# First attention and first experts: the norming of seven units inside the last unit, and norm, gate and experts in one block

## The chip, the cores and the metric

The kernel runs on one core of one Trainium2 chip. The metric is the device time of one execution in microseconds; the profile is one execution taken by the hardware profiler.

## The reference

Two gated cross-attention layers with feed-forward parts, over x of 1024 tokens x 128 and a context of 6404 keys x 96. What the change touches is layer 0:

```
h    = layernorm(x)
q, k, v = h @ Wq, ctx @ Wk, ctx @ Wv            # 16 heads of 8, 6404 keys
x    = x + tanh(g_xattn[0]) * (softmax(q k^T / sqrt(8)) v) @ Wo
h    = layernorm(x)
logits = h @ gate_w                             # 8 experts, the best two, softmax of their logits
y    = sum_e combine[t, e] * (gelu(h @ w1[e] + b1[e]) @ w2[e] + b2[e])
x    = x + tanh(g_ffn[0]) * y
```

Layer 1 then attends to the same context with 8 heads of 64, for which the context rows are centred on the mean of the unmasked keys; a causal self-attention and a capped expert layer follow.

## The kernel before

The program is a row of blocks. In a block each engine has a queue of instructions written out by hand, and waits on semaphores; all engines meet at a block's end, where `Mem.close` has SP clear the semaphores of the block's pool.

`attention0_block` (L567) works through 8 units. A unit is a group of four heads and one half of the tokens (512), and runs over 51 key tiles of 128 keys. In each tile TensorE makes two pairs of score matmuls (L674), ScalarE two exponentials of 128x1024 (L808), and TensorE weighs the values with them in four matmuls (L686), one tile behind. The eight `bank` buffers of PSUM are split: four for the scores, three (`mp`) for the maxima of the next unit (L662 on TensorE, L774 on VectorE), one for the result `acc`. Rows 32j to 32j+7 of `acc` are head j's sums, row 32j+8 its sum of exponentials. The maxima are spread over the steps of the units before, and are finished before the last unit starts. ScalarE's `keep` (L787) copies `acc` to `Oraw` at each unit's end.

`project_block` (L829) loads its constants and the output weights `wox`, picks the sums of all units out of `Oraw` (L874), takes one reciprocal (L893), spreads it over the rows of each unit (L881), multiplies (L896), projects (L886) and adds to x (L903). It also loads the context rows `ctx_sb`, 2.4 MB.

`norm_block` is a layer norm with its transposes; `gate_block` loads the gate's weights, makes the logits (L939) and the weights `comb` of the two chosen experts.

`experts0_block` (L983) loads all experts' weights. For each expert TensorE makes four chunks of the hidden layer (L1076, PSUM double-buffered), ScalarE the Gelu (L1108), TensorE the down projection (L1065), VectorE `acc += yp * comb` (L1144). The first down projection starts after expert 1's chunks. Beside this VectorE centres the context rows: times the mask (L1121), sum over the keys (L1123), minus the mean (L1134), times the mask again (L1149), each over 128x4896 elements; from expert `FIRST_E` = 3 on TensorE transposes them (L1056), a chunk behind each chunk of the hidden layer.

Of the kernel before, what the change touches and what calls it, by code (L numbers as in the profile page):

```python
# [566 lines left out]
def attention0_block(nc, A, T):  # L567
# [50 lines left out]
    zer = m.sem("a0_zeros")  # L618

# [22 lines left out]
    with nc.Block() as block:  # L642
        @block.tensor
        def _(pe):
# [45 lines left out]

            def first_maxima(n):
# [48 lines left out]
        @block.vector  # L740
        def _(dve):
            nc.vector.memset(zeros[:], 0.0).then_inc(zer, 1)
            for n, (x, c) in enumerate(FIRST):
                m2 = upto[:, x, :, :]
                if not ROUNDED[c]:
                    dve.wait_ge(fscored, n + 1)
                    nc.vector.tensor_reduce(fmax[:, x, :, c // 4], bank[:, 2 * (n % 4):2 * (n % 4) + 2, 0:MF], AX.X, ALU.max).then_inc(freduced, 1)
# [17 lines left out]
            for k, (u, n, w) in enumerate(JOBS):  # L765
# [10 lines left out]
                if k == last_of[u]:  # L776
# [4 lines left out]
                                            negate=True).then_inc(negm_ready, 1)  # L781

        @block.scalar
        def _(act):
# [27 lines left out]
            keep(NU0 - 1)  # L812

        @block.sync
        def _(sp):
# [3 lines left out]
            for u in range(NU0):  # L819
                g, f = u // 2, u % 2  # L820
                sp.wait_ge(negmT_ready, u + 1)
                for i, base in enumerate(BASE):
                    for b in range(2):
                        sp.dma_start(Q2[base:base + 1, 2 * g + b, f * HALF:(f + 1) * HALF],
                                     negmT[8 * i + 4 * b:8 * i + 4 * b + 4, u % 2, :]).then_inc(shift_ready[u % 2], 16)
    m.close()


def project_block(nc, tag, A, T, Oraw, wo, out, base, factor, ctx_sb=None):  # L829
# [19 lines left out]
    with nc.Block() as block:  # L849
        @block.sync  # L850
        def _(sp):
# [6 lines left out]
            if ctx_sb is not None:  # L858
                sp.wait_ge(zeroed, 2)
                sp.dma_start(ctx_sb[:, 0:KF, :], A["ctx"][0, 0:KF * P, :].rearrange("(p t) d -> p t d", t=KF)).then_inc(T["ctx_loaded"], 16)  # L860
                sp.dma_start(ctx_sb[0:TAIL, KF, :], A["ctx"][0, KF * P:CTX, :]).then_inc(T["ctx_loaded"], 16)

        @block.gpsimd
        def _(pool):
            nc.gpsimd.memset(wox[:], 0.0).then_inc(zeroed, 1)
            if ctx_sb is not None:
                nc.gpsimd.memset(ctx_sb[:, KF, :], 0.0).then_inc(zeroed, 1)
# [23 lines left out]
        def _(dve):  # L891
# [5 lines left out]
            for f in range(2):  # L897
                dve.wait_ge(projected, f + 1)
                o, b, y = out[:, 4 * f:4 * f + 4, :], base[:, 4 * f:4 * f + 4, :], yp[:, f, :, :]
                if factor is None:  # L900
                    nc.vector.tensor_tensor(o, y, b, ALU.add)
                else:
                    nc.vector.scalar_tensor_tensor(out=o, in0=y, scalar=factor, in1=b, op0=ALU.mult, op1=ALU.add)  # L903
    m.close()


def gate_block(nc, tag, A, T, xT, gate_w, comb):


    E = 8  # L910
    m = Mem(nc)
    gw = m.sb(f"{tag}_gw", [P, E])
    L = m.sb(f"{tag}_L", [P, NT, E])
    top = m.sb(f"{tag}_top", [P, NT, 8])
    idx = m.sb(f"{tag}_idx", [P, NT, 8], U32)
    idf = m.sb(f"{tag}_idf", [P, NT, 8])
    w = m.sb(f"{tag}_w", [P, NT, 2])
    one = m.sb(f"{tag}_one", [P, 2, NT, E])
    dif = m.sb(f"{tag}_dif", [P, NT])
    ex = m.sb(f"{tag}_ex", [P, NT])  # L920
    den = m.sb(f"{tag}_den", [P, NT])
    lp = m.ps(f"{tag}_lp", [P, NT, HALF // NT])[:, :, 0:E]
    loaded = m.sem(f"{tag}_loaded")
    logits = m.sem(f"{tag}_logits")
    own = m.sem(f"{tag}_vector_chain")
    dif_ready = m.sem(f"{tag}_dif_ready")
    ex_ready = m.sem(f"{tag}_ex_ready")
    iota = T["iota8"]
    with nc.Block() as block:
        @block.sync  # L930
        def _(sp):
            sp.dma_start(gw[:], gate_w).then_inc(loaded, 16)
            sp.dma_start(iota[:], A["iota8"].partition_broadcast(P)).then_inc(loaded, 16)

        @block.tensor
        def _(pe):
            pe.wait_ge(loaded, 32)
            for i in range(NT):
                last = nc.tensor.matmul(lp[:, i, :], xT[:, i * P:(i + 1) * P], gw[:], start=True, stop=True)  # L939
            last.then_inc(logits, 1)  # L940

        @block.scalar
        def _(act):
            act.wait_ge(dif_ready, 1)
            nc.scalar.activation(ex[:], dif[:], ACT.Exp).then_inc(ex_ready, 1)

        @block.vector
        def _(dve):
            chain = Chain(dve, own)
            dve.wait_ge(logits, 1)  # L950
            dve.wait_ge(loaded, 32)
            chain.link(nc.vector.tensor_copy(L[:], lp[:]))
            for i in range(NT):
                last = nc.vector.max(top[:, i, :], L[:, i, :])
            chain.link(last)
            nc.vector.tensor_tensor(dif[:], top[:, :, 1], top[:, :, 0], ALU.subtract).then_inc(dif_ready, 1)
            for i in range(NT):
                last = nc.vector.max_index(idx[:, i, :], top[:, i, :], L[:, i, :])
            chain.link(last)
            chain.link(nc.vector.tensor_copy(idf[:], idx[:]))  # L960
            last = pick_experts(nc, one, iota, idf)
            chain.link(last)
            dve.wait_ge(ex_ready, 1)
            chain.link(nc.vector.tensor_scalar(den[:], ex[:], 1.0, None, ALU.add))
            chain.link(nc.vector.reciprocal(w[:, :, 0], den[:]))
            chain.link(nc.vector.tensor_tensor(w[:, :, 1], ex[:], w[:, :, 0], ALU.mult))
            for k in range(2):
                last = nc.vector.tensor_tensor(one[:, k], one[:, k], w[:, :, k].unsqueeze(2).broadcast_to([P, NT, E]), ALU.mult)
            chain.link(last)
            nc.vector.tensor_tensor(comb[:], one[:, 0, :, :], one[:, 1, :, :], ALU.add)  # L970
    m.close()
# [11 lines left out]
def experts0_block(nc, A, T, xT, comb, ctx_sb):  # L983

    tag, E, b1, b2, w1, w2 = "e0", 8, A["L0_ffn_b1"], A["L0_ffn_b2"], A["L0_ffn_w1"], A["L0_ffn_w2"]
# [3 lines left out]
    W1 = m.sb(f"{tag}_w1", [P, E, F])  # L989
    W2 = m.sb(f"{tag}_w2", [P, E, C, D])  # L990
    hT = m.sb(f"{tag}_hT", [P, 2, C, N])
    acc = m.sb(f"{tag}_acc", [P, NT, D])
    b1r = m.sb(f"{tag}_b1r", [E * C, P])
    b1T = m.sb(f"{tag}_b1T", [P, E * C])
    b2s = m.sb(f"{tag}_b2s", [E, D])
    combT = m.sb(f"{tag}_combT", [E, N])
    hp = m.ps(f"{tag}_hp", [P, 2, 2, HALF])
    yp = m.ps(f"{tag}_yp", [P, 2, 4, D])
    bp = m.ps(f"{tag}_bp", [P, 2, HALF])
    loaded = [m.sem(f"{tag}_w_loaded{e}") for e in range(E)]  # L1000
    bl = m.sem(f"{tag}_b_loaded")
# [9 lines left out]
    own = m.sem(f"{tag}_vector_chain")  # L1011
    cen = m.sb("ctx1_centred", [P, KT, CD])
# [19 lines left out]
    with nc.Block() as block:  # L1032
        @block.sync
        def _(sp):
            sp.dma_start(b1r[:], b1.rearrange("e (c p) -> (e c) p", p=P)).then_inc(bl, 16)
            sp.dma_start(b2s[:], b2).then_inc(bl, 16)
            for e in range(E):
                sp.dma_start(W1[:, e, :], w1[e]).then_inc(loaded[e], 16)
                sp.dma_start(W2[:, e, :, :], w2[e].rearrange("(c p) n -> p c n", p=P)).then_inc(loaded[e], 16)

        @block.gpsimd
        def _(pool):
            nc.gpsimd.memset(ones[:], 1.0).then_inc(onesr, 1)

        @block.tensor
        def _(pe):
            pe.wait_ge(bl, 32)
            nc.tensor.transpose(bp[:, 0, 0:E * C], b1r[:], T["ident"][0:E * C, 0:E * C]).then_inc(b1t, 1)

# [9 lines left out]
            def down(e):  # L1059
                pe.wait_ge(acted, C * (e + 1))  # L1060
                for b in range(2):
                    pe.wait_ge(added, 2 * e + b + 1)
                    for i in range(4 * b, 4 * b + 4):
                        for c in range(C):
                            last = nc.tensor.matmul(yp[:, b, i - 4 * b, :], hT[:, e % 2, c, i * P:(i + 1) * P],  # L1065
                                                    W2[:, e, c, :], start=(c == 0), stop=(c == C - 1))
                    last.then_inc(downed, 1)

            for e in range(E):
                pe.wait_ge(loaded[e], 32)  # L1070
                for c in range(C):
# [3 lines left out]
                    for hf in range(2):  # L1075
                        last = nc.tensor.matmul(hp[:, n % 2, hf, :], W1[:, e, c * P:(c + 1) * P],  # L1076
# [4 lines left out]
                if e == 0:  # L1081
                    pe.wait_ge(b1c, 1)
                    for i in range(NT):
                        last = nc.tensor.transpose(bp[0:E, i // 4, (i % 4) * P:(i % 4 + 1) * P], comb[:, i, :], T["ident"][:])
                    last.then_inc(cbt, 1)
                    pe.wait_ge(cbc, 1)
                    for i in range(NT):
                        last = nc.tensor.matmul(yp[:, i // 4, i % 4, :], combT[:, i * P:(i + 1) * P], b2s[:], start=True, stop=True)
                    last.then_inc(biased, 1)
                    pe.wait_ge(totalled, 1)  # L1090
                    pe.wait_ge(onesr, 1)
# [20 lines left out]
        def _(dve):  # L1112
            chain = Chain(dve, own)

# [5 lines left out]
            dve.wait_ge(T["ctx_loaded"], 32)  # L1120
            chain.link(nc.vector.tensor_tensor(cen[:], ctx_sb[:], keys, ALU.mult))  # L1121
# [1336 lines left out]
```

## Time and profile before

| | |
|---|---|
| median of three runs | 2934.38 us (2923.63 to 2938.26) |
| profiled execution | 2935.29 us, its span 2933.5 us |
| mean granted TensorE clock | 0.92 |
| TensorE busy | 2546.3 us, 87% |
| VectorE busy | 2273.2 us, 77% |
| ScalarE busy | 1612.3 us, 55% |
| GpSimd busy | 81.1 us, 3% |
| last unit of the first attention | about 1083 to 1181.5 us |
| from there to the first expert matmul | 1181.5 to 1238.8 us |
| experts of layer 0 | 1238.8 to about 1368.5 us |

A busy share is the time in which an engine had an instruction running. The granted clock is the share of TensorE's full 2.4 GHz: 1.00 is 2.4 GHz, 0.50 is 1.2 GHz. A float matmul stands in the rows as two passes.

### The profile page before, as it was taken

The numbers are of one execution on the slowest core, as the hardware profiler recorded it, in microseconds if no ns is written. First come the engines' busy times: TensorE is split into PE (matmuls) and PEld (weight loads), VectorE is DVE, ScalarE is ACT, GpSimd is POOL, SyncE is SP. The second block draws the span as 40 slices with busy tenths as digits, with TensorE's granted clock in tenths as the row PEclk, the third lists the DMA queues.
The fourth block names the chain that finished last, engine by engine and source line by source line (L and its number), as shares of the span: only waits on it lengthen the run. The fifth ranks groups of instructions, "written<-read, shape, count | busy, mean of one in ns | idle before, by whom it ended". The sixth has DMA issues, their size and how long they took to land. (4 is left out here: it accounts for less than half of the span.)

```text
span 2933.5 us, 38836 instructions
## 1 busy us (share of the span) xinstructions
PE 2546.3 (87%) x15356; PEld 899.4 (31%) x15356; DVE 2273.2 (77%) x2842; ACT 1612.3 (55%) x1776; POOL 81.1 (3%) x125
## 2 busy tenths in 40 slices
PE   5678988888989888597999999999999999857876
PEld 3111111111111111265333333333433343332234
DVE  4899999899999960443689999898989896556438
ACT  3867777777777789232544444444444444434522
POOL 3000000000000000000000000000000000020000
PEclk8589999999999999798999999999999999967878
DMA  7400000000000000200310000000000000020000
GB/s 176 109 1 1 1 1 1 1 1 1 1 1 1 1 1 1 89 14 7 133 41 1 1 27 24 4 23 28 1 4 23 28 1 8 4 68 1 1 10 8
DMA packets 38732, 62.30 MB, mean 21 GB/s; under 512 B 7863, under 2 KB 27810, under 8 KB 37048
## 3 DMA queue, kind: packets, MB, share of 16 engines
q1 hardware_dynamic: 34632, 44.78, 5.2%
q0 software_dynamic: 2816, 14.03, 1.6%
q8 instruction: 123, 2.02, 0.3%
q10 hardware_dynamic: 1104, 1.00, 0.1%
q14 instruction: 57, 0.47, 0.1%
HBM read 41.33 MB, written 18.38 MB: 20 GB/s over the span
## 5 line engine op out<-in xcount | busy, mean ns | idle before, releaser
L808 ACT ACTIVATE probs<-bank 128x1024 f32<-128x1024 f32 (+1 forms) x816 | 788.2, 1021 | 235.2 <-PE bank L674 234.2
L774 DVE TENSOR_REDUCE cmax<-bank 128x1 f32<-128x493 f32 (+1 forms) x973 | 844.3, 920 | 65.0 <-PE bank L662 41.2
L1754 ACT ACTIVATE probs<-scores,pen 128x1024 f32<-128x1024 f32 (+1 forms) x408 | 454.7, 1114 | 520.8 <-PE scores L1569 495.5
L1664 DVE TENSOR_REDUCE cmax<-maxps 128x2 f32<-128x986 f32 (+1 forms) x563 | 499.0, 910 | 43.1 <-PE maxps L1549 41.4
L1683 DVE TENSOR_TENSOR sums<-sums,probs 128x1024 f32<-128x1024 f32 (+1 forms) x400 | 487.0, 1218 | 55.0 <-ACT probs L1754 52.1
L662 PE MATMUL bank<-K,Q 50*128 50x493 bf16 x1456 | 386.0, 384 | 87.6 <-DVE cmax L774 76.1
L1584 PE MATMUL scores<-probs,Vs 128*64 128x512 f32 (+1 forms) x1632 | 445.8, 625 | 0.9 <-ACT probs L1754 0.8
L686 PE MATMUL bank<-probs,V 128*9 128x512 f32 (+1 forms) x3264 | 437.5, 609 | 5.7 <-ACT Oraw L787 5.1
L674 PE MATMUL bank<-Q,K 50*128 50x512 bf16 (+1 forms) x1632 | 358.6, 387 | 11.2 <-ACT probs L808 8.0
L662 PEld LDWEIGHTS bank<-K,Q 50*128 50x128 bf16 x1456 | 94.5, 93 | 574.1 <-DVE cmax L774 551.1
L1566 PE MATMUL scores<-qH,kH 64*128 64x512 f32 x816 | 237.4, 543 | 2.7 <-DMA shift<-negmT 2.7
L1549 PE MATMUL maxps<-k,q 64*128 64x493 bf16 x832 | 222.3, 379 | 16.3 <-DVE cmax L1664 13.0
L1566 PE MATMUL scores<-qL,kH 64*128 64x512 f32 x816 | 185.1, 400 | 0.0
L1566 PE MATMUL scores<-qH,kL 64*128 64x512 f32 x816 | 185.0, 399 | 0.0
L1569 PE MATMUL scores<-shift,ones 64*128 64x512 bf16 x816 | 183.5, 396 | 0.0
L1549 PEld LDWEIGHTS maxps<-k,q 64*128 64x128 bf16 x832 | 61.8, 94 | 311.6 <-DVE cmax L1664 175.2
L674 PEld LDWEIGHTS bank<-Q,K 50*128 50x128 bf16 (+1 forms) x1632 | 91.7, 94 | 131.5 <-ACT probs L808 118.5
L1584 PEld LDWEIGHTS scores<-probs,Vs 128*64 128x64 f32 (+1 forms) x1632 | 82.0, 136 | 130.8 <-issue 128.3
L893 DVE RECIPROCAL o_inv<-o_sums 128x512 f32<-128x512 f32 x2 | 6.7, 3358 | 141.7 <-PE o_sums L874 141.7
L1566 PEld LDWEIGHTS scores<-qH,kH 64*128 64x128 f32 x816 | 83.8, 193 | 100.1 <-issue 85.7
L2301 ACT ACTIVATE probs<-scores 128x1024 f32<-128x1024 f32 (+3 forms) x96 | 74.6, 811 | 69.1 <-PE scores L2186 53.8
L1566 PEld LDWEIGHTS scores<-qL,kH 64*128 64x128 f32 x816 | 99.1, 189 | 10.9
(305 smaller groups left out, 2120.7 us busy)
## 6 DMA issues: line engine op xcount, KB each, us to landing
v_dram<-probs SPq DMA_DIRECT2D x12, 768.0 KB, 3.9
K<-k_parts_dram SPq DMA_DIRECT2D x36, 200.1 KB
Vs<-v_dram POOLq DMA_DIRECT2D x3, 1664.0 KB, 6.8
Vs<-v_dram POOLq DMA_DIRECT2D x3, 1600.0 KB, 6.7
e_w<-in_L_ffn_w SPq DMA_DIRECT2D x16, 256.0 KB, 6.0
ctx_sb<-in_ctx SPq DMA_DIRECT2D x1, 2400.0 KB
ctx_sb<-in_ctx SPq DMA_DIRECT2D x12, 192.0 KB, 3.7
k_parts_dram<-k_parts SPq DMA_DIRECT2D x6, 384.0 KB, 8.1
```

Source lines behind the costliest of these rows:

```text
L662: ins = nc.tensor.matmul(mp[:, bank_of(k) + n - n0, 0:MW], Q2[r, 2 * g + b, q0:q0 + P], K2[r, 2 * g + b, k0:k0 + MW], start=True, stop=True)
L674: ins = nc.tensor.matmul(sp2[0:kn, n % 2, i, :], K2[r, pr, t * P:t * P + kn], Q2[r, pr, q0:q0 + HALF], start=True, stop=True)
L686: ins = nc.tensor.matmul(acc[32 * j:32 * j + VW, :], V[0:kn, t, 4 * (u // 2) + j, :], probs[0:kn, T0 % 2, j, :], start=(t == 0), stop=(t = ...
L774: nc.vector.tensor_reduce(cmax[:, u % 2, n:n + w], mp[:, bank_of(k):bank_of(k) + w, 0:MW], AX.X, ALU.max).then_inc(maxed, 1)
L808: nc.scalar.activation(probs[0:kn, T0 % 2, 2 * b:2 * b + 2, :], sp2[0:kn, n % 2, :, :], ACT.Exp, scale=scale).then_inc(probs_ready, 1)
L1549: ins = nc.tensor.matmul(mp[:, b + n - n0, 0:MW], q16[r, p, q0:q0 + P], k16[r, k0:k0 + MW], start=True, stop=True)
L1566: nc.tensor.matmul(sp2[:, T0 % 2, i, :], c[r, k], x[r, p, q], start=(n == 0), stop=False)
L1569: ins = nc.tensor.matmul(sp2[:, T0 % 2, i, :], ones1[r, :], shift1[r, u % 2, :], start=False, stop=True)
L1584: ins = nc.tensor.matmul(acc[HD1 * i:HD1 * i + HD1, :], Vs[0:kn, t, HD1 * i:HD1 * i + HD1], probs[0:kn, T0 % PROBS, i, :], start=(t == 0), ...
L1664: nc.vector.tensor_reduce(cmax[:, u % 2, n:n + w], mp[:, b:b + w, 0:MW], AX.X, ALU.max).then_inc(maxed, 1)
L1683: ins = nc.vector.tensor_tensor(sums[0:kn], sums[0:kn], pr, ALU.add)
L1754: nc.scalar.activation(probs[0:kn, T0 % PROBS, :, :], sp2[0:kn, T0 % 2, :, :], ACT.Exp, bias=T["pen"][0:kn, 1, t:t + 1], scale=scale).then ...
```

## The change

In the last unit (7) of the first attention, behind key tiles 4, 7, ..., 22, TensorE spreads the sums of one finished unit each with one matmul by a constant `sel`, and VectorE takes the reciprocal and multiplies. Behind tiles 34 to 37 it projects the first half of the tokens. The last unit is normed and the second half projected at the block's end, in two halves of 256 tokens. SP fetches `sel`, `wox`, the gate's weights, the biases and expert 0's weights in this block. `project_block` is left for the self-attention. Norm and gate move into `experts0_block`, whose SP queue fetches expert 1's weights, then the context rows, then the other experts. GpSimd makes the three elementwise passes over the context rows. The sum over the keys comes after the bias product and is cut in four; the bias product moves behind expert 1's chunks, the mean's matmul behind expert 2's, and the transposes of centred rows start at expert 4.

```diff
+    NORM_AT = {4 + 3 * u: u for u in range(U7)}
+    PROJECT_AT = 34
...
+            def project(f, i):
...
+                for g in range(NG):
+                    ins = nc.tensor.matmul(into, Oraw[:, 2 * g + f, i * P:(i + 1) * P], wox[:, g, :],
+                                           start=(g == 0), stop=(g == NG - 1))
...
+            def last_unit(t):
...
+                if t in NORM_AT:
+                    v = NORM_AT[t]
+                    if v == 0:
+                        pe.wait_ge(maxed, len(JOBS))
+                        pe.wait_ge(wloaded, 16 * (1 + GH))
+                    pe.wait_ge(acc_free, v + 1)
+                    if v >= 2:
+                        pe.wait_ge(normed, v - 1)
+                    nc.tensor.matmul(mp[:, v % 2, :], sel[:], Oraw[:, v, :], start=True, stop=True).then_inc(spread, 1)
+                i = t - PROJECT_AT
+                if 0 <= i < 4:
+                    if i == 0:
+                        pe.wait_ge(normed, U7)
+                    project(0, i)
...
                 done = max_jobs(done, 3 * T0 + 3)
+                if u == U7:
+                    last_unit(t)
             weigh(TILES - 1)
+            for h in range(2):
+                pe.wait_ge(kept_last, h + 1)
+                q = slice(256 * h, 256 * h + 256)
+                nc.tensor.matmul(mp[:, h, 0:256], sel[:], Oraw[:, U7, q], start=True, stop=True).then_inc(spread, 1)
+            for h in range(2):
+                pe.wait_ge(normed, U7 + h + 1)
+                for i in range(2 * h, 2 * h + 2):
+                    project(1, i)
...
+            def norm(v, q, b, n):
...
+                chain.link(nc.vector.reciprocal(inv[:, q], mp[:, b, 0:q.stop - q.start]))
+                nc.vector.tensor_tensor(Oraw[:, v, q], Oraw[:, v, q], inv[:, q], ALU.mult).then_inc(normed, 1)
...
+            for v in range(U7):
+                norm(v, slice(0, HALF), v % 2, v)
+            join(slice(0, 4), 1, mp[:, 2, :])
+            for h in range(2):
+                norm(U7, slice(256 * h, 256 * h + 256), h, U7 + h)
+            join(slice(4, 6), 2, acc)
+            join(slice(6, 8), 3, mp[:, 2, :])
...
-            keep(NU0 - 1)
+            act.wait_ge(weighed, TILES)
+            for h in range(2):
+                nc.scalar.activation(Oraw[:, U7, 256 * h:256 * h + 256], acc[:, 256 * h:256 * h + 256], ACT.Copy).then_inc(kept_last, 1)
...
+            sp.wait_ge(wzeroed, 1)
+            sp.dma_start(sel[:], A["sel"]).then_inc(wloaded, 16)
+            for j in range(GH):
+                sp.dma_start(wox[32 * j:32 * j + HD0, :, :],
+                             A["L0_xattn_Wo"].rearrange("(g j d) n -> j d g n", j=GH, d=HD0)[j]).then_inc(wloaded, 16)
...
-    FIRST_E = 3
+    FIRST_E, TOTAL_E, SPREAD_E = 4, 1, 2
...
+            for e in range(1, E):
+                if e == 2:
+                    sp.wait_ge(zeroed, 1)
+                    sp.dma_start(ctx_sb[:, 0:KF, :], A["ctx"][0, 0:KF * P, :].rearrange("(p t) d -> p t d", t=KF)).then_inc(ctx_loaded, 16)
...
+            pool.wait_ge(ctx_loaded, 32)
+            nc.gpsimd.tensor_tensor(cen[:], ctx_sb[:], keys, ALU.mult).then_inc(masked, 1)
+            pool.wait_ge(averaged, 1)
+            nc.gpsimd.tensor_tensor(cen[:], ctx_sb[:], mean[:].unsqueeze(1).broadcast_to([P, KT, CD]), ALU.subtract).then_inc(averaged, 1)
+            pool.wait_ge(averaged, 2)
+            nc.gpsimd.tensor_tensor(cen[:], cen[:], keys, ALU.mult).then_inc(centred, 1)
...
+            act.wait_ge(dif_ready, 1)
+            nc.scalar.activation(ex[:], dif[:], ACT.Exp).then_inc(ex_ready, 1)
             act.wait_ge(b1c, 1)
             for e in range(E):
                 for c in range(C):
...
-            chain.link(nc.vector.tensor_tensor(cen[:], ctx_sb[:], keys, ALU.mult))
-            nc.vector.tensor_reduce(total[:, CD:CD + 1], mask, AX.X, ALU.add)
-            chain.link(nc.vector.tensor_reduce(total[:, 0:CD], cen[:].rearrange("p t d -> p d t"), AX.X, ALU.add))
```

## Rows read from the trace of the kernel before

**Rows 1.** Page, busy time of the engines over the span.

```profile
PE 2546.3 (87%) x15356; PEld 899.4 (31%) x15356; DVE 2273.2 (77%) x2842; ACT 1612.3 (55%) x1776; POOL 81.1 (3%) x125
```

**Rows 2.** Timeline, last unit: start, length, engine, line, operation, count, idle before.

```profile
1124.51 55.90 ACT L808 ACTIVATE probs<-bank 128x1024 f32<-128x1024 f32 x59
...
1125.91 1.05 PE L686 MATMUL bank<-probs,V 128*9 128x512 f32 x8
...
1127.54 0.39 PE L674 MATMUL bank<-Q,K 50*128 50x512 bf16 x2 [0.26 <-ACT probs L808]
```

**Rows 3.** Timeline, end of the attention and `project_block`.

```profile
1180.46 1.04 PE L686 MATMUL bank<-probs,V 4*9 4x512 f32 x8 [0.56 <-ACT probs L808]
1181.57 0.60 ACT L787 ACTIVATE Oraw<-bank 128x512 f32<-128x512 f32 x1 [1.16 <-PE bank L686]
...
1189.36 3.34 PE L874 MATMUL o_sums<-Oraw,o_pick 128*32 128x512 f32 x16 [7.85 <-DMA o_wox<-in_L_xattn_Wo]
...
1192.77 3.36 DVE L893 RECIPROCAL o_inv<-o_sums 128x512 f32<-128x512 f32 x1 [117.94 <-PE o_sums L874]
...
1196.19 9.12 PE L881 MATMUL o_rp<-o_inv,o_spreader 128*128 128x512 f32 x16 [3.49 <-DVE o_inv L893]
...
1206.08 7.41 PE L886 MATMUL o_yp<-o_wox,Oraw 128*128 128x128 f32 x64 [0.78 <-DVE Oraw L896]
...
1213.53 0.75 DVE L903 SCALAR_TENSOR_TENSOR x<-o_yp,tg,x 128x512 f32<-128x512 f32 x1 [2.82 <-PE o_yp L886]
```

**Rows 4.** Timeline, norm and gate.

```profile
1215.74 1.64 DVE L131 BATCH_NORM_STATS2 ln_stats<-x 128x6 f32<-128x128 f32 x8 [1.45 <-PEq L102]
...
1221.49 0.60 ACT L166 ACTIVATE xT<-ln_tp 128x512 f32<-128x512 f32 x1 [0.43 <-PE ln_tp L158]
...
1225.90 3.58 PE L939 MATMUL g_lp<-g_gw,xT 128*128 128x8 f32 x16 [4.45 <-DMA iota<-in_iota]
...
1230.45 0.17 DVE L956 TENSOR_TENSOR g_dif<-g_top 128x8 f32<-128x8 f32 x1
...
1233.42 0.22 DVE L970 TENSOR_TENSOR comb<-g_one 128x64 f32<-128x64 f32 x1
```

**Rows 5.** Timeline, experts.

```profile
1238.76 6.02 PE L1076 MATMUL e_hp<-xT,e_w 128*128 128x512 f32 x8 [2.17 <-DMA e_w<-in_L_ffn_w]
...
1239.88 8.50 DVE L1123 TENSOR_REDUCE ctx_total<-ctx_centred 128x96 f32<-128x4896 f32 x1
...
1242.63 1.28 ACT L1108 ACT_TABLE_LOAD   x1 [5.80 <-PE e_hp L1076]
...
1250.97 2.05 PE L1088 MATMUL e_yp<-e_b2s,e_combT 8*128 8x128 f32 x16 [1.30 <-DVE e_combT L1126]
...
1253.24 8.76 PE L1076 MATMUL e_hp<-xT,e_w 128*128 128x512 f32 x16
...
1261.84 7.31 PE L1065 MATMUL e_yp<-e_w,e_hT 128*128 128x128 f32 x64
...
1268.98 7.03 PE L1076 MATMUL e_hp<-xT,e_w 128*128 128x512 f32 x16
```

**Rows 6.** GpSimd's groups and timeline; L2013 alone, then beside GpSimd: ns min/median/max.

```profile
L1773 POOL CAST k<-kH 128x512 bf16<-128x512 f32 x48 | 29.6, 616 | 777.8 <-ACT kH L1710 777.8
...
2604.13 1.47 POOL L1910 COPY queries_by_token<-queries_by_token 128x512 bf16<-128x512 bf16 x2 [26.82 <-ACT queries_by_token L1961]
...
L2013 DVE TENSOR_TENSOR rope_terms<-qkv,cos_sin x5: 417/418/424, 2599.7 to 2601.8; 128x256 f32<-128x256 f32 x5
...
L2013 DVE TENSOR_TENSOR rope_terms<-qkv,cos_sin x8: 413/621/832, 2604.0 to 2608.6; 128x256 f32<-128x256 f32 x8
```

**Rows 7.** Windows: length, PE, PEld, DVE, ACT, POOL busy, PEclk, DMA share, GB/s.

```profile
1185.00:1190.00 5.00, 0.64 (x4) 0.20 (x8) 0.00 (x0) 0.00 (x0) 0.00 (x0) 0.50 0.95 327
1196.20:1199.00 2.80, 2.80 (x4) 1.15 (x4) 0.69 (x1) 0.00 (x0) 0.00 (x0) 0.50 0.00 0
1253.00:1257.00 4.00, 4.00 (x8) 1.79 (x8) 3.84 (x6) 0.50 (x1) 0.00 (x0) 0.59 0.00 0
```

More of the change, by code:

```diff
@@ L618, in attention0_block @@
     zer = m.sem("a0_zeros")
+    x, sel, wox = T["x"], T["sel0"], T["wox0"]
+    inv = m.sb("inv0", [P, HALF])
+    wzeroed = m.sem("a0_wox_zeroed")
+    wloaded = m.sem("a0_wox_loaded")
+    spread = m.sem("a0_sums_spread")
+    normed = m.sem("a0_normed")
+    projected = m.sem("a0_projected")
+    kept_last = m.sem("a0_last_kept")
+    own = m.sem("a0_vector_chain")
+    U7 = NU0 - 1
+    NORM_AT = {4 + 3 * u: u for u in range(U7)}
+    PROJECT_AT = 34
     def key_tile(t):
@@ L781, in _, with join @@
                                             negate=True).then_inc(negm_ready, 1)
+            chain = Chain(dve, own)
+            def norm(v, q, b, n):
+                dve.wait_ge(spread, n + 1)
+                if n >= 1:
+                    dve.wait_ge(normed, n)
+                chain.link(nc.vector.reciprocal(inv[:, q], mp[:, b, 0:q.stop - q.start]))
+                nc.vector.tensor_tensor(Oraw[:, v, q], Oraw[:, v, q], inv[:, q], ALU.mult).then_inc(normed, 1)
+            def join(i, n, bank):
+                dve.wait_ge(projected, n)
+                w = P * (i.stop - i.start)
+                nc.vector.scalar_tensor_tensor(out=x[:, i, :], in0=bank[:, 0:w].rearrange("p (i d) -> p i d", d=D),
+                                               scalar=T["tg"][:, 0:1], in1=x[:, i, :], op0=ALU.mult, op1=ALU.add)
+            for v in range(U7):
[5 more added lines that the diff above has]
+            join(slice(6, 8), 3, mp[:, 2, :])
         @block.scalar
@@ L899, in _ @@
                 o, b, y = out[:, 4 * f:4 * f + 4, :], base[:, 4 * f:4 * f + 4, :], yp[:, f, :, :]
[L900 to L970, printed above, removed]
@@ L971, in gate_block @@
+                nc.vector.tensor_tensor(o, y, b, ALU.add)
     m.close()
@@ L999, in experts0_block @@
     bp = m.ps(f"{tag}_bp", [P, 2, HALF])
-    loaded = [m.sem(f"{tag}_w_loaded{e}") for e in range(E)]
-    bl = m.sem(f"{tag}_b_loaded")
+    tp = hp[:, 1, :, :].rearrange("p a (i d) -> p (a i) d", d=D)
+    lp = bp[:, 1, :].rearrange("p (i e) -> p i e", i=NT)[:, :, 0:E]
+    loaded = [T["e0_first_loaded"]] + [m.sem(f"{tag}_w_loaded{e}") for e in range(1, E)]
+    var_ready = m.sem("ln1_var_ready")
+    std_ready = m.sem("ln1_std_ready")
+    tile_ready = m.sem("ln1_tile_ready")
+    ntransposed = m.sem("ln1_transposed")
+    xT_ready = m.sem("ln1_xT_ready")
+    logits = m.sem("g0_logits")
+    dif_ready = m.sem("g0_dif_ready")
+    ex_ready = m.sem("g0_ex_ready")
+    comb_ready = m.sem("g0_comb_ready")
     upped = m.sem(f"{tag}_upped")
@@ L1075, in _ @@
                     for hf in range(2):
[L1076 removed]
+                        last = nc.tensor.matmul(hp[:, n % 2, hf, :], W1[e][:, c * P:(c + 1) * P],
                                                 xT[:, hf * HALF:(hf + 1) * HALF], start=True, stop=True)
@@ L1113, in _ @@
             chain = Chain(dve, own)
+            for i in range(NT):
+                last = nc.vector.bn_stats(stats[:, i, :], x[:, i, :])
+            chain.link(last)
+            for i in range(NT):
+                last = nc.vector.bn_aggr(mv[:, i, :], stats[:, i, :])
+            chain.link(last)
+            nc.vector.tensor_scalar(var[:], mv[:, :, 1], EPS_LN, None, ALU.add).then_inc(var_ready, 1)
+            dve.wait_ge(std_ready, 1)
+            chain.link(nc.vector.reciprocal(rstd[:], std[:]))
+            for i in range(NT):
+                nc.vector.tensor_scalar(xn[:, i, :], x[:, i, :], mv[:, i, 0:1], rstd[:, i:i + 1],
+                                        ALU.subtract, ALU.mult).then_inc(tile_ready, 1)
+            dve.wait_ge(logits, 1)
+            chain.link(nc.vector.tensor_copy(L[:], lp[:]))
+            for i in range(NT):
+                last = nc.vector.max(top[:, i, :], L[:, i, :])
+            chain.link(last)
+            nc.vector.tensor_tensor(dif[:], top[:, :, 1], top[:, :, 0], ALU.subtract).then_inc(dif_ready, 1)
+            for i in range(NT):
+                last = nc.vector.max_index(idx[:, i, :], top[:, i, :], L[:, i, :])
+            chain.link(last)
+            chain.link(nc.vector.tensor_copy(idf[:], idx[:]))
+            chain.link(pick_experts(nc, one, iota, idf))
+            dve.wait_ge(ex_ready, 1)
+            chain.link(nc.vector.tensor_scalar(den[:], ex[:], 1.0, None, ALU.add))
+            chain.link(nc.vector.reciprocal(w[:, :, 0], den[:]))
+            chain.link(nc.vector.tensor_tensor(w[:, :, 1], ex[:], w[:, :, 0], ALU.mult))
+            for k in range(2):
+                last = nc.vector.tensor_tensor(onew[:, k], one[:, k], w[:, :, k].unsqueeze(2).broadcast_to([P, NT, E]), ALU.mult)
+            chain.link(last)
+            nc.vector.tensor_tensor(comb[:], onew[:, 0, :, :], onew[:, 1, :, :], ALU.add).then_inc(comb_ready, 1)
             def keep_centred(k):
@@ L1129, in _ @@
                 nc.vector.tensor_copy(acc[:, 4 * b:4 * b + 4, :], yp[:, b, :, :]).then_inc(added, 1)
-            dve.wait_ge(spread, 1)
-            chain.link(nc.vector.tensor_scalar(count[:, 0:1], bp[:, 0, CD:CD + 1], 1.0, None, ALU.max))
-            chain.link(nc.vector.reciprocal(count[:, 1:2], count[:, 0:1]))
-            chain.link(nc.vector.tensor_scalar(mean[:], bp[:, 0, 0:CD], count[:, 1:2], None, ALU.mult))
-            chain.link(nc.vector.tensor_tensor(cen[:], ctx_sb[:], mean[:].unsqueeze(1).broadcast_to([P, KT, CD]), ALU.subtract))
+            dve.wait_ge(masked, 1)
+            nc.vector.tensor_reduce(total[:, CD:CD + 1], mask, AX.X, ALU.add)
+            for q in range(4):
+                d = slice(q * CD // 4, (q + 1) * CD // 4)
+                last = nc.vector.tensor_reduce(total[:, d], cen[:, :, d].rearrange("p t d -> p d t"), AX.X, ALU.add)
+            last.then_inc(totalled, 1)
             for e in range(E):
@@ L1147, in _ @@
                     last.then_inc(added, 1)
-                if e == 0:
-                    nc.vector.tensor_tensor(cen[:], cen[:], keys, ALU.mult).then_inc(centred, 1)
+                if e == TOTAL_E:
+                    dve.wait_ge(spread, 1)
+                    chain.link(nc.vector.tensor_scalar(count[:, 0:1], bp[:, 0, CD:CD + 1], 1.0, None, ALU.max))
+                    chain.link(nc.vector.reciprocal(count[:, 1:2], count[:, 0:1]))
+                    nc.vector.tensor_scalar(mean[:], bp[:, 0, 0:CD], count[:, 1:2], None, ALU.mult).then_inc(averaged, 1)
             dve.wait_ge(added, 2 * E + 2)
-            nc.vector.scalar_tensor_tensor(out=T["x"][:], in0=acc[:], scalar=T["tg"][:, 2:3], in1=T["x"][:], op0=ALU.mult, op1=ALU.add)
+            nc.vector.scalar_tensor_tensor(out=x[:], in0=acc[:], scalar=T["tg"][:, 2:3], in1=x[:], op0=ALU.mult, op1=ALU.add)
     m.close()
@@ L2413, in constants @@
             sumspread[32 * (u % 4) + r, u, 32 * j:32 * j + 32] = 1.0
+    sel = np.zeros((P, P), np.float32)
+    for j in range(GH):
+        sel[32 * j + HD0, 32 * j:32 * j + 32] = 1.0
     later = np.triu(np.full((P, P), -BIG, np.float32), 1)
```

126 lines of the change are left out of this document (83 added, 43 removed).

## The prediction

> **What bounds the kernel now.** I read the views in this order: the page, the timeline around the end of the first attention, the windows for clock and DMA, and the rows for single operations.
>
> The page gives a span of 2933.5 us and TensorE as the busiest engine [rows 1]. The change touches only the last unit of the first attention and what follows up to the second norm.
>
> In the last unit the bound is ScalarE: 59 exponentials stand back to back in 55.9 us, 0.947 us each, so a key tile takes 1.89 us [rows 2]. TensorE has little left in it. A pair of scores follows an exponential's end, then eight weighing passes hold TensorE 1.05 us, and the next pair of scores ends as the next exponential is due [rows 2]. So whatever is put behind a weighing delays the next exponential, almost one for one. VectorE has nothing to do in this unit: its next instruction is the reciprocal at 1192.77, idle for 117.9 us before it [rows 3].
>
> From the last weighing (end 1181.50) to the first expert matmul (1238.76) it is a chain, 57.3 us, in which each engine waits for another: loads (TensorE waits 7.85 us), picked sums, reciprocal, eight spreads (9.12 us), 64 passes of projection (7.41 us), norm, loads for the gate, gate, loads for the experts [rows 3, 4]. Then experts are TensorE's: 7.0 us up, 7.3 down, 14.0 for each [rows 5].
>
> **The change, part by part.** I count to one landmark, the start of the first down projection, at 1261.84 [rows 5], and then what comes after it.
>
> *Last unit.* Seven spreads and four projection steps are added to TensorE. A spread is two passes of 128x512, 7.03/16 = 0.44 us each at full clock [rows 5]; 7 x 0.88 = 6.2. A projection step is eight passes of 7.41/64 = 0.116 us, 0.93; four are 3.7 [rows 3]. Sum 9.9. Slack in the tile is a few hundredths on the tightest path (the score of 1127.54 waited 0.26 us for ScalarE [rows 2]); I take 0 of it. If half of the work fell into slack, 5 would be the cost: the bounds are 5 and 11, with waits. The reciprocal (3.36 us for 512 columns) and the multiply (0.69) fit the three tiles, 5.7 us, between spreads; VectorE is free. The loads (one 64 KB, four of 16 KB, and the weights) go to SP's queue behind the last shift rows, where nothing waits until the next block. So the last weighing ends at 1191.4.
>
> *Behind the last weighing.* Copy of half the unit 0.4 (the whole is 0.60), spread of 256 columns 0.7, reciprocal 1.75, multiply 0.43, the second half's reciprocal and multiply 2.2: 5.7 us. The projection of the second half, 32 passes, starts at 3.5 and takes 3.7 fast, or 7.4 at the lower clock. TensorE idled just before, and after 3.5 us of such idling its spreads ran at granted clock 0.50, the lower level [rows 3, 7]. Join 0.45. That makes 8.2 to 10.5. Block end and start: 1.46 us between the old join (end 1214.28) and the norm [rows 3, 4]; I take 1.9, two clears with more semaphores. The norm starts 11.5 us after the weighing, at 1202.9, against 1215.74.
>
> *Norm and gate.* The last xT copy ends 6.35 us after the norm's start, the 16 passes of logits take 3.58 [rows 4]. They no longer wait 3.8 us for loads: end at +9.9. The first two expert chunks follow at once (four passes each, at 0.43): +13.4. The gate's difference is ready 1.1 us after the logits. ScalarE then loads the Exp table, does ex, loads the Gelu table (1.28 us each [rows 5]) and finishes the first Gelu at about +15.0; chunks 2 and 3 end at +18.5. comb is ready 4.1 us after the logits [rows 4], at +14. Its transposes 1 us, expert 1 up 7.0 (8.76 before, at clock 0.59 [rows 5, 7]), bias 2.05, copy 0.7: the down projection starts at +29.3, which is 1232.2. Against 1261.84 this gives 29.6 us. The copy of combT (old wait 1.30 us) now hides behind expert 1. The sum over the keys, 8.5 us on VectorE [rows 5], hides behind down(0) and expert 2.
>
> *GpSimd.* Three passes of 128x4896 with two operands in SBUF move from VectorE to GpSimd. No row shows such a pass. The nearest is its cast of 512 columns with one input, 616 ns, 1.2 ns for an element [rows 6]: 5.9 us if a second operand is free, 11.8 if it doubles the cost. I take 11, near the upper end, as two reads are added. The Trainium skill (GPSIMD Engine Reference, section 3.1) has 4497 ns for 2048 elements of such an add; by it one pass would be 10.7 us, an estimate.
>
> The subtraction starts when the mean is there, 1.9 us after down(1) ends. Both passes end 1.9 + 2 x 11 + 0.3 = 24.2 us after it. TensorE wants the centred rows after one more expert and one chunk, 14.0 + 1.75 = 15.8. So it stalls 8.4 us in expert 4, and behind such an idle stretch it runs for some 4 us at the lower clock, 2 us more. Cost 10.4, plus 0.5 for the spread. Bounds: 0 at 5.9 us a pass, 12 at 11.8.
>
> *A lock at the gate.* The first pass (rows times mask) starts when the rows of ctx have landed. They are issued at +0.9 behind 0.5 MB of weights; at 327 GB/s [rows 7] and 2 us to first data, 3.0 MB land at about +10 to +11. The gate's difference is due at +11.0. It is a VectorE operation with two inputs in SBUF, and beside GpSimd's copies such operations grew: 128x256 took 417 to 424 ns alone and up to 832 with them, each of these waiting for a GpSimd copy of about 0.75 us to end [rows 6]. I read this as one of them waiting for the whole instruction of the other. So the difference waits until about +21. ex, both tables and the Gelus queue behind it on ScalarE; chunk 2 starts at +25 in place of +15, its eight passes partly at the lower clock: 12 us lost. Where the difference slips past before the rows land, the expert masks are caught instead; comb comes at about +24 in place of +14, TensorE waits 5 us, with the clock 7.5 us lost. The Trainium skill (SBUF — State Buffer, section "SBUF: two separate sides") says the same, that this port pair is an exclusive lock held for the whole instruction; the trace agrees, with 832 against 418 ns.
>
> *Sum.* 29.6 - 10.9 = 18.7 without the lock; 6.7 or 11.2 with it. I take 9. The profiled execution took 2935.3 (span 2933.5 and 1.8 around it), the median of the runs is 2934.4, one less. So 2935.3 - 9 - about 0.9 is 2925.5.
>
> **Rivals.** *No lock at the gate:* the rows land after comb, or the port is shared. For it: the sums put landing and difference within 1 us of each other; against it the 832 ns. It gives 18.7: 2915.7. *Fast GpSimd:* 5.9 us a pass. The cast's rate speaks for it, two operands against it. The stall in expert 4 goes (+10.4) and the lock shrinks by 5: 9 + 15.4 is 24: 2910. *Slow GpSimd:* this ends on the other side. Each us more a pass costs two in expert 4 and one at the gate. From 9 us of gain, 14 us a pass is break-even, and by 19 us (3.9 ns for an element) the time is 2934.4 + 15 = 2949.5. For it: the mask is read by a broadcast, and no row shows one; against it: even the copies held up by VectorE took 1.5 ns. *The moved work is hidden:* if TensorE's slack took the spreads, 5 us more gain, 2920.5; this is inside the range.
>
> **How the numbers follow.** Chances: the lock case 0.65, no lock 0.17, fast GpSimd 0.1, slow GpSimd 0.08. The lock case has its own range, 2916 to 2933. The range 2907 to 2937 takes in the three other than the slow one. 0.5% is 14.7 us, about what a measurement of this kernel tells from no change. Faster than 2919.7: 0.14 of no lock, 0.1 of fast GpSimd, and 0.17 of the lock case, 0.41. Slower than 2949: 0.07. The rest, 0.52, is within.
>
> **What would show it.** Exponentials of the last unit with eleven gaps of 0.8 to 0.9 us. A norm start about 13 us earlier. GpSimd's three passes of some 11 us. A VectorE subtraction or comparison in the gate that lasts as long as the first of them. A TensorE wait of 8 us in expert 4 for GpSimd. The forecast is wrong if the passes take under 8 us, if no gate operation is held, or if the exponentials stay gapless.

## The result, and the profile after

The changed kernel takes 2921.78 us (median of 20 runs, 2917.17 to 2925.71) against 2934.17 us before; ratio 0.9963, 95% interval 0.9954 to 0.9973. By the ratio it is 11 us faster (8 to 13.5), by the medians 12.4. The forecast was 2925.5, with no more than 0.5% either way as the likeliest. The two profiled executions differ by more, 2933.5 and 2917.1 us of span. One reason is that the changed kernel's profiled execution (2918.88 us timed) lies 2.9 us under its median and that of the kernel before (2935.29 us) 1.1 us over. The landmarks of both timelines say where the 16.4 us of these two spans lie:

| stage (profiled execution, us) | before | after | |
|---|---|---|---|
| last unit of the attention, from weighing end to weighing end | 99.45 | 109.79 | +10.3 |
| weighing end to start of the norm | 34.24 | 12.77 | -21.5 |
| norm to first down projection | 46.10 | 33.23 | -12.9 |
| first down projection to the sum into x | 105.33 | 112.98 | +7.7 |
| from there to the end | 1566.3 | 1566.1 | -0.2 |

Two rows on which the table's first and last two lines rest, before and then after: the weighing that ends the unit ahead of the last, and the sum into x.

```profile
1081.01 1.04 PE L686 MATMUL bank<-probs,V 4*9 4x512 f32 x8
1367.17 1.28 DVE L1151 SCALAR_TENSOR_TENSOR x<-e_acc,tg,x 128x1024 f32<-128x1024 f32 x1
```

```profile
1081.24 1.04 PE L698 MATMUL bank<-probs,V 4*9 4x512 f32 x8
1351.05 1.28 DVE L1257 SCALAR_TENSOR_TENSOR x<-e_acc,tg,x 128x1024 f32<-128x1024 f32 x1
```

Two stages gain 34.4 us and two give back 18. What follows reads the four in turn.

The timeline of the last unit (answers to [rows 2]: start, length, engine, line, operation, count, idle before):

```profile
1099.57 1.13 PE L722 MATMUL bank<-Oraw,sel 128*128 128x512 f32 x2
...
1100.73 3.36 DVE L837 RECIPROCAL inv<-bank 128x512 f32<-128x512 f32 x1 [2.59 <-PE bank L722]
1101.12 5.72 ACT L880 ACTIVATE probs<-bank 128x1024 f32<-128x1024 f32 x6 [0.95 <-PE bank L686]
```

The gapless row of 59 exponentials is gone: at a spread ScalarE waits mostly 0.95 us (once 1.07, once 1.24) for the score queued behind it, then runs six exponentials. At the four projection steps it waits 1.10, 0.66, 0.67 and 0.66 us. VectorE's reciprocal fits easily.

The end of the attention and the norm's start (answers to [rows 3, 4]):

```profile
1191.03 1.04 PE L698 MATMUL bank<-probs,V 4*9 4x512 f32 x8 [0.56 <-ACT probs L880]
1192.14 0.66 ACT L886 ACTIVATE Oraw<-bank 128x256 f32<-128x256 f32 x2 [1.16 <-PE bank L698]
...
1196.10 5.34 PE L707 MATMUL bank<-wox,Oraw 128*128 128x128 f32 x32 [1.46 <-DVE Oraw L838]
...
1201.48 0.48 DVE L844 SCALAR_TENSOR_TENSOR x<-bank,tg,x 128x256 f32<-128x256 f32 x1 [1.30 <-PE bank L707]
...
1204.84 1.64 DVE L1191 BATCH_NORM_STATS2 ln_stats<-x 128x6 f32<-128x128 f32 x8 [2.88 <-PEq L102]
```

The chain of loads, picked sums, reciprocal and eight spreads is gone; 32 passes of projection are left, 5.34 us with part of them at the lower clock. The two block ends take 2.88 us.

Gate and first expert:

```profile
1211.20 1.28 ACT L1176 ACT_TABLE_LOAD   x1
1211.24 3.58 PE L1112 MATMUL e_bp<-gate_w,ln_xT 128*128 128x8 f32 x16 [0.69 <-ACT ln_xT L1174]
1214.67 10.01 PE L1142 MATMUL e_hp<-ln_xT,e_first_w 128*128 128x512 f32 x16
...
1215.79 0.17 DVE L1207 TENSOR_TENSOR g_dif<-g_top 128x8 f32<-128x8 f32 x1
...
1217.33 8.55 DVE L991 TENSOR_TENSOR g_one<-iota,g_idf 128x64 f32<-128x64 f32 x2
1217.37 8.43 POOL L1097 TENSOR_TENSOR ctx_centred<-ctx_sb,mf 128x4896 f32<-128x4896 f32 x1 [12.24 <-DMA ctx_sb<-in_ctx]
...
1226.94 0.22 DVE L1220 TENSOR_TENSOR g_comb<-g_one_weighed 128x64 f32<-128x64 f32 x1
1227.32 1.03 PE L1151 MATMUL e_bp<-ident,g_comb 128*8 128x128 f32 x8 [2.64 <-DVE g_comb L1220]
```

Two comparisons of 64 elements, 0.36 us in the kernel before, last 8.55 us: they start at 1217.33, GpSimd's first pass at 1217.37, and both are done within 0.1 us of each other, at 1225.88 and 1225.80. comb comes 8 us late, and TensorE waits 2.64 us for it.

Experts:

```profile
1238.07 7.38 PE L1130 MATMUL e_yp<-e_first_w,e_hT 128*128 128x128 f32 x64 [0.88 <-DVE e_acc L1231]
...
1261.54 10.55 POOL L1099 TENSOR_TENSOR ctx_centred<-ctx_sb,ctx_mean 128x4896 f32<-128x4896 f32 x1 [35.75 <-DVE ctx_mean L1255]
...
1272.17 8.38 POOL L1101 TENSOR_TENSOR ctx_centred<-ctx_centred,mf 128x4896 f32<-128x4896 f32 x1
1273.54 1.88 PE L1142 MATMUL e_hp<-ln_xT,e_w 128*128 128x512 f32 x4
...
1280.61 1.09 PE L1121 MATMUL e_bp<-ident,ctx_centred 128*96 128x128 f32 x4 [5.19 <-POOL ctx_centred L1101]
1281.49 3.44 PE L1142 MATMUL e_hp<-ln_xT,e_w 128*128 128x512 f32 x4
```

TensorE waits 5.19 us for GpSimd in expert 4, and its next four passes take 3.44 us in place of 1.88: the granted clock is 0.56 from 1281.5 to 1285.0. The windows of that stretch and of the first chunks of expert 0, in the columns of [rows 7]:

```profile
1281.50:1285.00 3.50, 3.50 (x8) 1.44 (x8) 0.69 (x1) 0.04 (x1) 0.00 (x0) 0.56 0.00 0
1214.70:1218.70 4.00, 4.00 (x6) 1.80 (x7) 3.71 (x29) 0.39 (x2) 1.33 (x1) 0.50 1.04 350
```

### The profile page after: what moved, and what is told of

Same layout as the page of the kernel before. It is cut to its first block and busy times, and to the rows that moved or that the text cites. A ratio compares the mean times of both kernels' runs of the same rounds, so it can differ in the third digit from the quotient of the medians.

```text
span 2917.1 us, 38770 instructions
## 1 busy us (share of the span) xinstructions
PE 2538.2 (87%) x15342; PEld 896.6 (31%) x15342; DVE 2289.5 (78%) x2852; ACT 1612.4 (55%) x1777; POOL 108.4 (4%) x128
## 5 line engine op out<-in xcount | busy, mean ns | idle before, releaser
L686 PE MATMUL bank<-Q,K 50*128 50x512 bf16 (+1 forms) x1632 | 356.7, 387 | 11.2 <-ACT probs L880 8.9
L1672 PEld LDWEIGHTS scores<-qH,kL 64*128 64x128 f32 x816 | 99.5, 191 | 2.0
```

Source lines behind the costliest of these rows:

```text
L686: ins = nc.tensor.matmul(sp2[0:kn, n % 2, i, :], K2[r, pr, t * P:t * P + kn], Q2[r, pr, q0:q0 + HALF], start=True, stop=True)
L1672: nc.tensor.matmul(sp2[:, T0 % 2, i, :], c[r, k], x[r, p, q], start=(n == 0), stop=False)
```

## Experiments

The theory to test: the last unit has no slack for work behind the weighing; a GpSimd pass holds small VectorE operations with SBUF operands until it ends; GpSimd's last two passes stall expert 4. The rivals stand with each run. The stage landmarks were read in each profile, because the work ahead of them varies: the last unit began between 1080.7 and 1092.0 us in these executions, as much as the effects in question. What comes behind the sum into x, which no edit touches, took 1563.0 to 1569.3 us. Four kernels (thin slices behind the weighing, whole spreads between the pairs, context rows first, the pass on the difference) ran once each, and only their landmarks are used.

**The joined block alone.** The attention and `project_block` are as before.

```diff
+    project_block(nc, "o0", A, T, T["Oraw"], A["L0_xattn_Wo"], x, x, T["tg"][:, 0:1])
...
-                if u == U7:
-                    last_unit(t)
```

> The attention and the separate norming and projecting block are as before, without the load of the context rows; norm, gate and experts are in one block as in the change, with the weights fetched during attention. By the stages of the two traces: norm starts at about 1215.7, the sum into x behind the experts 146.2 us later, 1362; 5 us less than before and 11 more than the changed kernel, ratio to before 0.998. Rival, the gain is all from the joined block and the moved norming is worth nothing: ratio 0.995.

The sum into x stands at 1361.1, 146.14 us behind the norm's start (expected 1362 and 146.2). That is 6.0 us earlier than before, and 5.3 less behind the norm's start. From the norm on the stages repeat those of the changed kernel within 0.1 us. The whole time does not show it: ratio 1.0009, interval 0.9990 to 1.0028, and the expected 0.998 lies outside. In the profiled execution the rest of the program, behind the sum into x, took 1569.3 us, 3 more than in either kernel, though it is the same code; why stays open. So the split of the gain rests on the landmarks: 5 to 6 us from the joined block, and 10 to 12 from the moved norming, 34.99 - 12.77 = 22.2 less behind the weighing for 10 to 12 more in the unit. The rival (nothing from the norming, ratio 0.995) falls by the landmarks and by the timed interval. This run also gives the last unit without spreads at full clock throughout, 97.55 us; with them, at full clock, it is 107.75 or 107.76 in three executions (the runs with pieces, with the context rows first and with the pass on the difference, all below). ScalarE's waits for TensorE's scores in the unit (us in all, times, longest), in this run and in the one with pieces:

```profile
ACT probs L808 <- PE bank L674: 0.6, 1, 0.6
```

```profile
ACT probs L880 <- PE bank L686: 10.7, 12, 1.2
```

The difference of 10.1 us is the unit's growth of 10.2. By the waits of the changed kernel some 7.1 us of it are the seven spreads and 3.1 the four projection steps.

**Spreads made twice.**

```diff
+                    nc.tensor.matmul(mp[:, v % 2, :], sel[:], Oraw[:, v, :], start=True, stop=True)
                     nc.tensor.matmul(mp[:, v % 2, :], sel[:], Oraw[:, v, :], start=True, stop=True).then_inc(spread, 1)
```

> Each of the seven spreads in the last unit is made twice. Theory, the last unit has no slack on the path from weighing to score: the last weighing ends 7 x 0.88 = 6.2 us later, the time is 6 us longer than that of the changed kernel. Rival, the spreads run in TensorE's slack and the 10.6 us that the last unit grew come from something else (VectorE's reads of PSUM beside ScalarE's): no change, or under 1 us.

```profile
1101.29 1.12 PE L722 MATMUL bank<-Oraw,sel 128*128 128x512 f32 x2
1102.25 1.02 PE L723 MATMUL bank<-Oraw,sel 128*128 128x512 f32 x2
1103.20 0.61 PE L686 MATMUL bank<-Q,K 50*128 50x512 bf16 x4
...
1103.69 5.72 ACT L881 ACTIVATE probs<-bank 128x1024 f32<-128x1024 f32 x6 [1.81 <-PE bank L686]
```

ScalarE's wait goes from 0.95 to 1.81 us for one more spread, which holds TensorE's queue for 0.96 us (1101.29 to 1102.25): nearly one for one. The last unit takes 115.04 us, 5.3 to 7.3 more than with single spreads; ratio 0.9994 (0.9972 to 1.0016), against 0.9963. The rival (the spreads run in TensorE's slack) falls.

**Slices, and their place.** Each spread in four matmuls of 128 columns and each projection step in its four matmuls, one to a tile, between the two pairs of scores; then the same slices behind the weighing; then whole spreads between the pairs.

```diff
+                v, k = divmod(t - NORM_AT, 4)
...
+                    c = slice(P * k, P * k + P)
+                    ins = nc.tensor.matmul(mp[:, v % 2, c], sel[:], Oraw[:, v, c], start=True, stop=True)
...
                     score(T0, b)
+                    if u == U7 and b == 0:
+                        last_unit(t)
```

> Each spread is cut into four of 128 columns and each projection step into its four matmuls, one of them to a tile, and they stand between the two pairs of scores instead of behind the weighing. Theory: each tile has some 0.27 us in which TensorE waits for ScalarE at that place, a slice needs 0.23 us, so the last unit takes 98 to 101 us (107.8 to 109.8 with the whole spreads, 97.6 without any). Rival, TensorE is full and place and size do not matter: 108 us.

> The thin slices of the run before, but behind the weighing, where the whole spreads stood. If the place decides, the next score is late by each slice and the last unit takes 106 us or more. If the size decides, 98 to 101 us as between the pairs.

> Whole spreads and whole projection steps as in the changed kernel, but between the two pairs of scores instead of behind the weighing. If the place lets each of the eleven use the 0.27 us of its own tile, the last unit takes 97.6 + 11 x (0.95 - 0.27) = 105 us; if only the thin slices help, 107.8 us.

The last unit took 103.41 us with slices between the pairs, where the theory expected 98 to 101 and the rival 108. So the theory was too hopeful by 2.4 us and the rival is out by 4.6. It took 107.76 with slices behind the weighing (expected 106 or more if the place decides) and 107.26 with whole spreads between the pairs (expected 105 or 107.8). The last two began at a lower clock: 0.88 in the first 14.3 us of the unit and 0.86 in the first 12.5. In the kernel before it was 0.74 for 12.9 us, and the unit took 99.45 against 97.55 us at full clock; in proportion the lower clock is worth about 1 us in each of the two, an estimate. So size alone is worth about 1 us and place alone about 1.5, from one execution each, and which is the larger is not shown. Together they take 4.3 of the 10.2 us back: both are needed. Why not more, one tile of the slices between the pairs shows:

```profile
1112.91 0.39 PE L686 MATMUL bank<-Q,K 50*128 50x512 bf16 x2
...
1113.23 0.49 PE L724 MATMUL bank<-Oraw,sel 128*128 128x128 f32 x2
...
1113.65 0.39 PE L686 MATMUL bank<-Q,K 50*128 50x512 bf16 x2
...
1113.97 1.04 PE L698 MATMUL bank<-probs,V 128*9 128x512 f32 x8
```

A slice holds the queue from 1113.23 to 1113.65, 0.42 us, not a quarter of a spread: whole, it holds the queue for 1.06 us (1099.57 to 1100.63 in the changed kernel). Of the 0.42 us some 0.2 does not shrink with the columns ((1.06 - 0.42) / 3 is 0.21 for 128 columns), an estimate. The two weight loads that every slice brings are the likely cause, but no run separates them. The tile is 2.04 us long with it, 0.15 over ScalarE's 1.89. The timed ratio is 0.9949 (0.9931 to 0.9966).

**GpSimd's first pass behind the gate.**

```diff
             pool.wait_ge(ctx_loaded, 32)
+            pool.wait_ge(comb_ready, 1)
```

> GpSimd's first pass waits for comb. Lock theory: the two comparisons of the gate (8.55 us in the changed kernel) take 0.4 us, comb stands 8 us earlier, TensorE's wait of 2.64 us before comb's transposes is gone, and the down projection of expert 0 starts 2.6 us earlier; the pass itself is still hidden. Rival, TensorE's wait has another cause (ex, the tables): no change of the landmark. Time against the kernel before: 0.995 by the lock theory, 0.996 by the rival, so the trace decides.

```profile
1223.68 0.36 DVE L991 TENSOR_TENSOR g_one<-iota,g_idf 128x64 f32<-128x64 f32 x2
...
1225.12 0.23 DVE L1221 TENSOR_TENSOR g_comb<-g_one_weighed 128x64 f32<-128x64 f32 x1
...
1225.51 8.39 POOL L1098 TENSOR_TENSOR ctx_centred<-ctx_sb,mf 128x4896 f32<-128x4896 f32 x1 [14.03 <-DVE g_comb L1221]
```

The comparisons take 0.36 us again, comb ends 14.2 us behind the norm's start in place of 22.3, and the down projection starts at +30.44 in place of +33.23 (microseconds behind the norm's start, as everywhere below): 2.8 us where 2.6 was expected, and the sum into x 3.1 us earlier. The lock theory stands. The time (0.9967, 0.9944 to 0.9990) is too blunt for it.

**The pass earlier.** First by issuing the context rows ahead of expert 1's weights (`if e == 2` becomes `if e == 1`), then by one more pass started when the logits are done.

> The context rows are issued ahead of expert 1's weights, so they land about 2 us earlier, near +10.4 us of the norm's start, and GpSimd's first pass meets the gate's difference (due at +11.0) instead of the comparisons. Lock theory: the difference lasts about 8 us, ex and the first Gelu stand about 8 us later, expert 0's last chunks end near +25 (+19.8 in the changed kernel), the down projection of expert 0 starts at +36 (+33.2). Rival, only a slowing in proportion: the small operation is not seen to grow and the down projection starts at +33 or earlier.

```profile
1215.44 0.17 DVE L1207 TENSOR_TENSOR g_dif<-g_top 128x8 f32<-128x8 f32 x1
1216.74 7.58 DVE L1211 CAST g_idf<-g_idx 128x64 f32<-128x64 uint32 x1
```

This was a miss: the rows landed 1.1 us earlier, not 2, the pass began at +11.4, the difference had slipped through at +11.0, and the down projection started at +32.4, not at +36. What it held is the cast of the indices, 7.58 us in place of 0.20. The kernel with doubled spreads met the same cast, for 7.50 us.

> GpSimd makes one more pass of 128x4896 (the mask times itself, result not used), started when the logits are done, 1.1 us ahead of the gate's difference; the pass over the context rows waits for comb. Lock theory, as the prediction had it: the difference lasts until the pass ends, about 7.5 us instead of 0.17, the first Gelu stands behind ex, so expert 0's chunks 2 and 3 are late and the down projection of expert 0 starts at +36 us of the norm's start (+30.4 without this pass). Rival, small operations slip through: difference under 1 us, +30.4.

```profile
1215.36 8.35 POOL L1097 TENSOR_TENSOR ctx_centred<-mf 128x4896 f32<-128x4896 f32 x1 [9.79 <-PE e_bp L1116]
1216.24 7.49 DVE L1211 TENSOR_TENSOR g_dif<-g_top 128x8 f32<-128x8 f32 x1
```

```profile
1226.46 5.79 PE L1146 MATMUL e_hp<-ln_xT,e_first_w 128*128 128x512 f32 x7 [6.28 <-ACT e_hT L1188]
```

Here the difference is held until the pass ends (1223.73 and 1223.71), TensorE waits 6.28 us for the first Gelus, and the down projection starts at +38.0 against +30.4 (expected +36). That is the first case of the prediction's lock, with 7.6 us in place of 12. And it happens without any such edit. The kernel with whole spreads between the pairs has the changed kernel's expert block word for word, and in its execution the rows landed at +10.9:

```profile
1213.55 8.38 POOL L1097 TENSOR_TENSOR ctx_centred<-ctx_sb,mf 128x4896 f32<-128x4896 f32 x1 [10.62 <-DMA ctx_sb<-in_ctx]
```

```profile
1213.61 8.35 DVE L1207 TENSOR_TENSOR g_dif<-g_top 128x8 f32<-128x8 f32 x1
```

Seven profiled executions, of as many kernels, share this block up to the first down projection. The pass began between +10.9 and +12.5, and the down projection of expert 0 at +32.4 to +34.8 in six of them, at +38.0 in this one. So the change holds a race between the landing of the rows and the gate, and its outcome moves the down projection by some 5 us. It was seen between kernels that share the block, each in one execution; that it differs between executions of one kernel is likely but not shown.

**The last passes in pieces.**

```diff
+            for k in range(4):
+                a, b = 12 * k, (12 * k + 12 if k < 3 else KT)
+                nc.gpsimd.tensor_tensor(cen[:, a:b, :], ctx_sb[:, a:b, :], mean[:].unsqueeze(1).broadcast_to([P, b - a, CD]), ALU.subtract).then_inc(averaged, 1)
+                pool.wait_ge(averaged, k + 2)
+                nc.gpsimd.tensor_tensor(cen[:, a:b, :], cen[:, a:b, :], keys[:, a:b, :], ALU.mult).then_inc(centred, 1)
...
-                pe.wait_ge(centred, 1)
+                pe.wait_ge(centred, min(k // 3, 3) + 1)
```

> The subtraction and the second masking are cut in four pieces of key tiles, and TensorE waits only for the piece that it transposes. Theory: GpSimd's two passes (10.55 and 8.38 us) are why TensorE waits 5.19 us in expert 4, and the lower clock behind it costs 1.6 us more; both vanish, 6.8 us. Rival: four times the fixed cost on GpSimd makes the passes longer and a later chunk waits instead, under 3 us gained. Against the kernel before 0.994.

```profile
1283.32 1.88 PE L1144 MATMUL e_hp<-ln_xT,e_w 128*128 128x512 f32 x4
1285.04 0.60 PE L1123 MATMUL e_bp<-ident,ctx_centred 128*96 128x128 f32 x4
1285.48 1.88 PE L1144 MATMUL e_hp<-ln_xT,e_w 128*128 128x512 f32 x4
```

No idle time, and these passes take the 1.88 us of full clock. From the down projection to the sum into x it takes 105.63 us, 7.35 less than in the changed kernel and 0.3 more than before. The four pairs of passes take 20.2 us in all, the two whole ones 19.0; no chunk waits. Ratio 0.9945 (0.9926 to 0.9965).

**All three.** The first pass behind comb, the last two in pieces, slices between the pairs.

> Three edits together: GpSimd's first pass behind comb, its other passes in four pieces, thin slices between the pairs of scores. If their gains add: 3.1 + 7.3 + 9, 19 us under the changed kernel, a ratio of 0.990 to the kernel before. If one eats the other, under 14 us.

2904.15 us (four runs), ratio 0.9896 (0.9877 to 0.9914): better than both kernels. The landmarks: last unit 103.41, down projection at +30.44, sum into x at 1336.98 against 1351.05, 14.1 us less than the changed kernel, and 15.6 less counted from the start of the last unit; the timed ratios differ by 20 us. By landmarks the three single gains were 6.4, 3.1 and 7.35 us, 16.8 together. Behind the first down projection 5.7 us were gained and not 7.35: its first 64 passes took 9.01 us here, at a granted clock of 0.83, in place of 7.38. Why the timed gain is larger than that of the landmarks is not shown. In this kernel no engine waits for GpSimd in the experts.

## Where the prediction was right, and where only near

*The last unit.* Predicted 9.9 us, measured 10.2 at equal clock. The reading, that whatever stands behind a weighing delays the next exponential almost one for one, was confirmed by doubling the spreads. The two terms were off in opposite ways: seven spreads cost 7.1 us, not 6.2, and four projection steps 3.1, not 3.7. That the sum is so close is in part luck.

*Behind the last weighing.* Predicted 8.2 to 10.5 to the join, measured 9.9; the block ends were put at 1.9 and took 2.9. The norm started at 1204.84, predicted 1202.9.

*Norm, gate and expert 0.* The logits ended at +9.98, predicted +9.9. Without the lock the down projection starts at +30.4, predicted +29.3: the first passes of expert 0 ran at granted clock 0.50, which the prediction had put at full clock. One step was wrong in order: it had ScalarE load the Exp table behind the difference. It was loaded at 1211.20, ahead of it.

*The lock.* The mechanism was right, its size too large: 2.8 us here and 7.6 with the difference held, where 7.5 and 12 were predicted. The pass took 8.4 us, not 11; part of the clock's cost was there without the lock; and the early table load took 1.28 us out of the path. The first of the two subcases, the difference held, did not happen in the changed kernel's profile, since the rows landed at +12.5, not at +10 to +11; in the execution with whole spreads between the pairs it did. The landing was also added up wrongly: the prediction's own figures, 3.0 MB at 327 GB/s and 2 us to first data, give +11.2 even from the block's start, which is behind the difference's +11.0. The Trainium skill (SBUF — State Buffer, section "SBUF: two separate sides") calls the port pair an exclusive lock, held for the full instruction, and names operations in a two-port mode beside those with two inputs in SBUF. The held difference (7.49 and 8.35 us) agrees; the held cast (7.58 us for 64 elements a partition, one input) fits if it ran in such a mode, which no row shows.

*Expert 4.* Predicted 8.4 us of waiting and 2 of lower clock, measured 5.2 and 1.6. The mis-sized term is GpSimd's pass: 8.4 and 10.6 us where 11 was taken. Removing the wait gave back 7.35 us.

*Sum.* The prediction's terms gave 9 us, and the timed gain is 11. The landmarks of the two profiles gave 16. From 9 to there: the lock was taken at 9.7 and cost 2.8 (+6.9), what comes behind the first down projection at 10.9 and cost 7.7 (+3.2), the norm started 1.3 us later behind the weighing, the last unit cost 0.4 more and expert 0 1.1 more; that is 16.3. Two errors of one sign, both from GpSimd's pass taken too long and a held operation's effect too large, made most of it. So the mechanisms were the predicted ones, but that the forecast came within 4 us of the median is partly luck: the terms are 7 us off the profiled pair, and the timed gain happens to be smaller. The race could be why it is smaller, and so could the stretches ahead of the last unit and behind the sum into x, which varied by as much; which it is, is not shown.

## What to carry to other kernels

Before work is moved to GpSimd to free VectorE, list the VectorE operations with SBUF operands that can fall into the pass, however small, and order the pass by a semaphore instead of by when a load lands. Cut a pass whose result is used in pieces into the same pieces. Where two engines run in step, work put on the one can go on the time nearly in full; look for the place in the queue where it waits for the other, and count the fixed time that every slice adds (some 0.2 us here).

## What was not expected of the hardware

- VectorE's `MAX8` (0.08 us, beside the pass on the difference) and `FIND_INDEX8` (0.16 us, with the context rows first) ran as fast beside a GpSimd pass as without one, while the difference or the cast behind them was held some 7.5 us.
- GpSimd's pass of 4896 elements took 8.4 us with the mask as second operand (one value for 96 elements), in every kernel here, and 10.55 with the mean (96 values repeated): 1.7 and 2.2 ns for an element.
- The landing of the same 2.4 MB load varied by 1.6 us between the executions of seven kernels that share the block (+10.9 to +12.5 behind the norm's start).
